# Second attention: row tiles visited in twos

### What is the reference?

```python
def _L1_xattn_ref(query, key, value, mask, wq, wk, wv, wo):
    q = (query @ wq).reshape(bs, s, 32, 128).transpose(0, 2, 1, 3)
    k = (key @ wk).reshape(bs, s, 8, 128).transpose(0, 2, 1, 3)
    v = (value @ wv).reshape(bs, s, 8, 128).transpose(0, 2, 1, 3)
    q = _rope(q)
    k = _rope(k)
    qg = q.reshape(bs, 8, 4, s, 128)
    scores = jnp.einsum('bhgqd,bhkd->bhgqk', qg, k) / scale
    masked = jnp.where(mask[:, None, None].astype(bool), scores, -1000000000.0)
    w = jax.nn.softmax(masked, axis=-1)
    out = jnp.einsum('bhgqk,bhkd->bhgqd', w, v)
    out = out.reshape(bs, 32, s, 128).transpose(0, 2, 1, 3).reshape(bs, s, 32 * 128)
    return out @ wo

x = x + jnp.tanh(g_xattn[1]) * _L1_xattn_ref(_layernorm(x), ctx_4096, ctx_4096, mask, wq, wk, wv, wo)
```

### What does the change do?

In the groups with a query projection the loop goes over pairs of tiles: two attends, two transposes, two query projections, two output projections, each two in a row. The accumulators of `attend` hold two tiles each (one 2 KB bank for each half of the rows), and the split into high and low part handles both tiles of a pair in one instruction for each half (`two_high`, `two_low`). The turn of the banks in `order` follows. The last group keeps its loop over single tiles.

```diff
@@ -1100,7 +1100,7 @@
 
         a_ps = att.a_ps
         s_ps = [al.ps("s_ps0", [P, D]), al.ps("s_ps1", [P, D])]
-        o_ps = [al.ps(f"o_ps{b}", [P, GH, SEQ]) for b in range(2)]
+        o_ps = [al.ps(f"o_ps{b}", [P, 2, GH, SEQ]) for b in range(2)]
         s = {n: al.sem(n) for n in (
             "cap0", "wo_hi", "wo_lo",
             "qsw", "qcos", "qsin", "qrot", "score", "cap", "mx", "sub", "expd", "ssum", "srec", "norm",
@@ -1116,8 +1116,8 @@
         AHEAD = 3
         LATE = range(PAIRS - 2, PAIRS)
         order = [("late", t) for t in LATE] + [("q", i) for i in range(AHEAD)]
-        for t in range(PAIRS + 1):
-            order += [("q", t + AHEAD)] * (t + AHEAD < QT) + [("out", t - 1)] * (t > 0)
+        for u in range(0, PAIRS, 2):
+            order += [("q", i) for i in (u + AHEAD, u + AHEAD + 1) if i < QT] + [("out", u), ("out", u + 1)]
         place = {use: n for n, use in enumerate(order)}
 
         def bank(kind, i, first=False):
@@ -1176,7 +1176,14 @@
                     act.wait_ge(s["av"], PAIRS * g + t + 1)
                     after(act, s["wo"], PAIRS * g + max(t - 1, 0))
                     for b in range(2):
-                        act.activation(oh[:, t % 2, :, b], o_ps[b][:], ACT.Copy).then_inc(s["ohi"], 1)
+                        act.activation(oh[:, t % 2, :, b], o_ps[b][:, t % 2], ACT.Copy).then_inc(s["ohi"], 1)
+
+                def two_high(u):
+
+                    act.wait_ge(s["av"], PAIRS * g + u + 2)
+                    after(act, s["wo"], PAIRS * g + u)
+                    for b in range(2):
+                        act.activation(oh[:, :, :, b], o_ps[b][:], ACT.Copy).then_inc(s["ohi"], 2)
 
                 def transposed(t):
                     act.wait_ge(s["t"], PAIRS * g + t + 1)
@@ -1204,20 +1211,24 @@
                         swap(g + 1, i)
                 if not late(g):
                     wo_high(g, woh)
-                for t in range(PAIRS):
-                    if q or t:
-                        out_high(t)
-                    if t + 2 < PAIRS:
-                        transposed(t + 2)
-                    if q and t + AHEAD < QT:
-                        swap(g + 1, t + AHEAD)
-                    if t + AHEAD == QT and q:
-                        act.wait_ge(s["q"], QT * (g + 2))
+                for u in range(0, PAIRS if q else 0, 2):
+                    two_high(u)
+                    if u + 2 < PAIRS:
+                        transposed(u + 2)
+                        transposed(u + 3)
+                    for i in range(u + AHEAD, min(u + AHEAD + 2, QT)):
+                        swap(g + 1, i)
+                    if u + AHEAD + 1 == QT:
                         if wq:
                             att.wq_high(act, g + 2)
                         else:
                             wo_high(g + 1, wqh)
-                    if not q and t >= 3:
+                for t in range(0 if q else PAIRS):
+                    if t:
+                        out_high(t)
+                    if t + 2 < PAIRS:
+                        transposed(t + 2)
+                    if t >= 3:
                         experts.copy(act, xt_ps, t - 3)
                 if not q:
                     for t in range(PAIRS - 3, PAIRS):
@@ -1341,8 +1352,14 @@
                 def out_low(t):
                     for b in range(2):
                         dve.wait_ge(s["ohi"], 2 * (PAIRS * g + t) + b + 1)
-                        dve.tensor_tensor(ol[:, t % 2, :, b], o_ps[b][:], oh[:, t % 2, :, b].bitcast(F32),
+                        dve.tensor_tensor(ol[:, t % 2, :, b], o_ps[b][:, t % 2], oh[:, t % 2, :, b].bitcast(F32),
                                           ALU.subtract).then_inc(s["olo"], 1)
+
+                def two_low(u):
+                    for b in range(2):
+                        dve.wait_ge(s["ohi"], 2 * (PAIRS * g + u) + 2 * b + 2)
+                        dve.tensor_tensor(ol[:, :, :, b], o_ps[b][:], oh[:, :, :, b].bitcast(F32),
+                                          ALU.subtract).then_inc(s["olo"], 2)
 
                 def add(g, t):
                     dve.wait_ge(s["wo"], PAIRS * g + t + 1)
@@ -1379,18 +1396,21 @@
                         normalise(3)
                     if q and i < AHEAD - 1:
                         rotate(g + 1, i)
-                for t in range(PAIRS):
-                    if q or t > 1:
+                for u in range(0, PAIRS if q else 0, 2):
+                    two_low(u)
+                    for i in range(u + AHEAD, min(u + AHEAD + 2, QT + 1)):
+                        rotate(g + 1, i - 1)
+                        if i < QT:
+                            cosine(g + 1, i)
+                    if u not in LATE:
+                        add(g, u)
+                        add(g, u + 1)
+                for t in range(0 if q else PAIRS):
+                    if t > 1:
                         out_low(t)
-                    if q and t + AHEAD <= QT:
-                        rotate(g + 1, t + AHEAD - 1)
-                    if q and t + AHEAD < QT:
-                        cosine(g + 1, t + AHEAD)
-                    if not q:
-                        experts.keep(dve, m_ps, t - 5)
-                    if t and (t - 1 not in LATE or not q):
+                    experts.keep(dve, m_ps, t - 5)
+                    if t:
                         add(g, t - 1)
-                    if not q and t:
                         experts.moments(dve, x_all, s["x"], PAIRS * g, t - 1)
                         experts.apply(dve, x_all, t - 1)
                 if not q:
@@ -1460,11 +1480,12 @@
                                                      start=True, stop=True)
                     last.then_inc(s["score"], 1)
                 def attend(t):
-                    pe.wait_ge(s["pt"], PAIRS * g + t + 1)
-                    after(pe, s["olo"], 2 * (PAIRS * g + t))
+                    if not q or t % 2 == 0:
+                        pe.wait_ge(s["pt"], PAIRS * g + t + (2 if q else 1))
+                        after(pe, s["olo"], 2 * (PAIRS * g + t))
                     for b in range(2):
                         r = slice(b * SEQ, b * SEQ + SEQ)
-                        last = pe.matmul(o_ps[b][:].rearrange("p h q -> p (h q)"), vr[r, t, :], PT[r, t, :],
+                        last = pe.matmul(o_ps[b][:, t % 2].rearrange("p h q -> p (h q)"), vr[r, t, :], PT[r, t, :],
                                          start=True, stop=True)
                     last.then_inc(s["av"], 1)
 
@@ -1474,7 +1495,7 @@
                     if t == 0:
                         pe.wait_ge(s["wo_lo"], GH * g + GH)
                     wait_bank(g, kind, t, q)
-                    pe.wait_ge(s["olo"], 2 * (PAIRS * g + t) + 2)
+                    pe.wait_ge(s["olo"], 2 * (PAIRS * g + (t + 1 - t % 2 if q or kind == "late" else t)) + 2)
                     three_passes(pe, bank("out", t)[:], lambda h: (oh[:, t % 2, h].rearrange("p b q -> p (b q)"),
                                             ol[:, t % 2, h].rearrange("p b q -> p (b q)")),
                                  lambda h: (parts[0][:, h], parts[1][:, h]), GH).then_inc(s["wo"], 1)
@@ -1499,15 +1520,24 @@
                 if q:
                     project_q(g + 1, AHEAD - 1)
                 pe.wait_ge(s["v_in"], 16 * g + 16)
-                for t in range(PAIRS):
+                for u in range(0, PAIRS if q else 0, 2):
+                    attend(u)
+                    attend(u + 1)
+                    if u + 2 < PAIRS:
+                        transpose(u + 2)
+                        transpose(u + 3)
+                    for i in range(u + AHEAD, min(u + AHEAD + 2, QT)):
+                        project_q(g + 1, i)
+                    if u not in LATE:
+                        project_out(g, u)
+                        project_out(g, u + 1)
+                for t in range(0 if q else PAIRS):
                     attend(t)
                     if t + 2 < PAIRS:
                         transpose(t + 2)
-                    if q and t + AHEAD < QT:
-                        project_q(g + 1, t + AHEAD)
-                    if t and (t - 1 not in LATE or not q):
+                    if t:
                         project_out(g, t - 1, parts=parts)
-                    if not q and t >= 3:
+                    if t >= 3:
                         experts.transpose(pe, ident, xt_ps, t - 3)
                         experts.logits(pe, m_ps, t - 4)
                 if not q:
```

### What does the profiler show before the change?

One profiled execution on the slowest core, in us unless ns is written; L12 is line 12 of the kernel. 1 busy time (PEld: TensorE's weight loads), 2 busy tenths in 40 slices (PEclk: granted clock), 3 DMA queues, 4 the chain that ended last, 5 costly groups with the idle time before them and its releaser, 6 DMA issues. The chain is left out here.

```text
span 846.2 us, 16470 instructions
## 1 busy us (share of the span) xinstructions
PE 775.2 (92%) x6160; PEld 573.4 (68%) x6160; DVE 567.2 (67%) x976; ACT 363.2 (43%) x710; POOL 317.5 (38%) x246
## 2 busy tenths in 40 slices
PE   6899999999988998789989999999999999999895
PEld 3676677677674556567767767767777677677683
DVE  4787777769662675684684774864955946837866
ACT  6646555574643322353353343243343433533321
POOL 2744653555351331543352352433423423513010
PEclk9999999999999999989999999999999999999996
DMA  7522202201115310021210310210300301100002
GB/s 287 174 81 75 72 9 68 74 29 45 50 51 139 113 50 21 1 75 50 101 51 1 99 50 0 99 50 0 134 14 30 119 0 50 50 0 26 1 1 101
DMA packets 35412, 51.65 MB, mean 61 GB/s; under 512 B 5676, under 2 KB 17964, under 8 KB 35380
## 3 DMA queue, kind: packets, MB, share of 16 engines
q1 hardware_dynamic: 35235, 50.93, 18.4%
q10 hardware_dynamic: 144, 0.29, 0.1%
HBM read 40.73 MB, written 10.49 MB: 61 GB/s over the span
## 5 line engine op out<-in xcount | busy, mean ns | idle before, releaser
L1243 POOL TENSOR_TENSOR g_qsw<-g_qsw,att_sinq 128x512 f32<-128x512 f32 x64 | 82.5, 1293 | 190.1 <-ACT g_qsw L1161 190.1
L87 PE MATMUL att_a_ps<-att_xTh,att_wql 128*128 128x512 f32 x256 | 106.5, 416 | 15.7 <-DVE g_qcos L1292 11.1
L1161 ACT ACTIVATE g_qsw<-att_a_ps 64x512 f32<-64x512 f32 x128 | 75.8, 592 | 97.6 <-PE att_a_ps L87 80.4
L1292 DVE TENSOR_TENSOR g_qcos<-att_a_ps,att_cosq 128x512 f32<-128x512 f32 x64 | 44.1, 689 | 85.9 <-ACT g_qsw L1161 85.8
L87 PE MATMUL att_a_ps<-att_xTh,att_wqh 128*128 128x512 f32 x256 | 100.4, 392 | 0.0
L87 PE MATMUL att_a_ps<-att_xTl,att_wqh 128*128 128x512 f32 x256 | 100.4, 392 | 0.0
L87 PE MATMUL att_a_ps<-g_woh,g_ol 128*128 128x512 f32 x224 | 90.6, 404 | 0.0
L87 PE MATMUL att_a_ps<-g_woh,g_oh 128*128 128x512 f32 x224 | 88.7, 396 | 0.0
L87 PE MATMUL att_a_ps<-g_wol,g_oh 128*128 128x512 f32 x224 | 88.3, 394 | 0.0
L1179 ACT ACTIVATE g_oh<-g_o_ps 128x256 fp32r<-128x256 f32 x128 | 42.1, 381 | 98.0 <-PE g_o_ps L1467 97.7
L1350 DVE SCALAR_TENSOR_TENSOR all_x_all<-att_a_ps,all_small,all_x_all 128x512 f32<-128x512 f32 x64 | 47.9, 749 | 50.9 <-PE att_a_ps L87 50.9
(11 more groups left out here) (185 smaller groups left out, 1674.6 us busy)
## 6 DMA issues: line engine op xcount, KB each, us to landing
att_wq_land<-in_wq SPq DMA_DIRECT2D x8, 1024.0 KB, 7.0
att_wo_land<-in_wo SPq DMA_DIRECT2D x8, 1024.0 KB, 5.2
k_scratch<-a_krot SPq DMA_DIRECT2D x8, 512.0 KB, 2.6
v_scratch<-a_vrow SPq DMA_DIRECT2D x8, 512.0 KB, 3.6
att_kT<-k_scratch SPq DMA_DIRECT2D x8, 512.0 KB, 5.0
att_vr<-v_scratch SPq DMA_DIRECT2D x8, 512.0 KB, 3.3
a_ctx_t<-in_ctx SPq DMA_DIRECT2D x8, 256.0 KB, 3.7
a_land<-in_wk SPq DMA_DIRECT2D x8, 256.0 KB, 3.9
```

The lines of the kernel that those rows point to most:

```text
L87: last = pe.matmul(out, w, m, start=(k == 0 and n == 0), stop=(k == k_steps - 1 and n == 2))
L1161: act.activation(qsw[h:h + 64, i % 2], bank("q", i, first)[64 - h:128 - h, :], ACT.Copy)\
L1243: pool.tensor_tensor(t, t, sinq[:].rearrange("p (o q) -> p o q", o=1).broadcast_to([P, D // SEQ, SEQ]), ALU.mult).then_inc(s["qsin"], 1)
L1292: dve.tensor_tensor(qcos[:, i % 2].rearrange(per_seq, q=SEQ), bank("q", i, first)[:].rearrange(per_seq, q=SEQ), cosq[:].rearrange("p (o q) ...
```

### What were the times without the change?

| | before |
|---|---|
| median of 3 executions | 847.52 us (847.06 to 847.94) |
| profiled execution: time, span | 848.11 us, 846.2 us |
| mean granted TensorE clock | 0.973 of full speed |
| TensorE (PE) busy | 775.2 us, 92% |
| VectorE (DVE) busy | 567.2 us, 67% |
| ScalarE (ACT) busy | 363.2 us, 43% |
| GpSimd (POOL) busy | 317.5 us, 38% |
| ScalarE copy PSUM to SBUF 128x256, L1179; exponential 128x512, L1172 | 381 ns; 632 ns |
| ScalarE swap 64x512, L1161 (two for a query tile) | 592 ns |
| VectorE low part 128x256, L1344; addition 128x512, L1350; cosine 128x512, L1292 | 418 ns; 749 ns; 689 ns |

### Faster or slower?

New time over old: 0.9925, so faster.

The change made the kernel faster: 841.21 us (840.23 to 842.51, four executions) against 847.73 us (847.06 to 848.12), a ratio of 0.9925 with a 95% interval of 0.9908 to 0.9942.

The account below looks back on a forecast made before the run. TensorE was taken to set the pace in group bodies, VectorE at heads. Savings of 5.9 to 8.4 us less 5.3 us given back made -0.6 to -3.1 us, likeliest -2.0: 845.5 us, range 842.5 to 849.0.

Parts of the forecast that it names:

- about 0.21 us is the price of leaving a run and entering the next: TensorE, group body: of an attend visit's 0.84 us, 0.63 us is the attend; each merge removes the remaining 0.21 us.
- two attends in a row at 2 x 0.63 us: TensorE, group body: adjacent attends each keep their full 0.63 us, so merging eight visits into four saves 0.84 us a group.
- the second attend fills faster: TensorE, group body: a merge then saves perhaps 0.3 us instead of 0.21 us, 1.2 us a group.
- The other way that the forecast named: TensorE, body: entry price belongs to each attend, merging saves nothing, 5.3 us at heads remain: 852.8 us; chance of slower 0.22.
- The give-back at the head: VectorE, group head: tile 7's parts come with tile 6's, first score limit 0.75 us later, 5.3 us over seven groups.
- I add no new wait: Projection banks: one run between uses, 2.8 us, against 1.2 us of swaps and 0.7 us of cosine, so no added wait.

### Why was the prediction wrong in its size?

The change was forecast to take 2.0 us off (range 842.5 to 849.0 us) and took off 6.5 us, to 841.21 us. The direction was right, and so were the two places: TensorE gains in the body of each group (from the third query projection to the next scores), VectorE gives some of it back at the head (from the scores to the third query projection). The price in the body was half of what it is, and put on the long runs of projection products instead of on the attends. The terms are these.

- **The main cause: TensorE enters and leaves the 64-row `attend` products half as often.** A single attend between two runs of 128x512 products costs 0.84 us, two in a row cost 1.27 us: 0.43 us for each attend and 0.41 us for going in and out. The change has four such entries a group instead of eight, and from the third query projection to the next scores a group fell from 41.00 to 39.41 us, 1.59 us. With the two attends of a pair separated by a transpose, in the same merged visit, a pair's visit took 2.02 us, what two single visits take, and the kernel was no faster than the one before (847.9 us against 846.6 us). With the attends adjacent and the transposes moved into the middle of the query projections a group took 58.63 us, against 58.46 us with the change and 59.46 us before. So it is the adjacency of the attends that pays, not the number of visits. Parting three pairs of four made the body 1.10 us longer, and visiting the last pair singly 0.41 us; together they are 1.51 of the 1.59 us (the parts of the gain were measured one by one, and do not add up to better than 0.1 us).
- **The step that failed: "about 0.21 us is the price of leaving a run and entering the next", with two attends in a row at 2 x 0.63 us.** Two in a row take 1.07 us from the first start to the next product, and not 1.26 us. The 0.21 us were the attend's visit less the 0.63 us from the attend's start to the next product's start. But those 0.63 us hold about 0.2 us of the way out of the attend products as well. The price of an entry and exit is 0.41 us, and four of them are 1.6 us a group instead of the forecast 0.84 to 1.2 us. The forecast did allow that "the second attend fills faster", with 0.3 us; the row of a single attend could not show how much. The other way that the forecast named, that the price belongs to each attend and merging saves nothing, was right about what is paid for; but two adjacent attends pay once.
- **The give-back at the head: the sign was right, the size too large (3.7 us instead of 5.3).** VectorE got the low parts of two tiles after the last attend, in two instructions of 686 ns; its first limit of the scores came 0.64 us later after their first product (2.07 against 1.43 us), and the third query projection 0.59 us later, where 0.75 us was forecast. With the last two tiles visited singly the head went back from 19.05 to 18.47 us and the body grew by 0.41 us: at the last pair, merging costs more than it brings, by 0.17 us a group.
- **"I add no new wait": right for groups 1 to 6, wrong for group 0.** The forecast looked at the two PSUM banks that the projections share. In group 0 the first output projection waits 1.8 us for GpSimd, which finishes the low part of the output weights 31.1 us after the group's first score product with the change as before it, and the second one waits 0.6 us for a bank. The body of group 0 gained 0.43 us where those of the others gained 1.59 us. With query and output projections alternating the wait for GpSimd was 4.4 us, group 0 3.5 us longer than with the change, and the kernel no faster than the one before (846.9 against 846.6 us).
- **What mattered little in groups 1 to 6.** Two like projections in a row are worth 0.2 us a group (58.64 against 58.46 us with the projections alternating). The larger split instructions are worth nothing in the body (39.40 us with splits of single tiles, 39.41 us with the change).

The sum by the trace: 6 x 1.59 + 0.43 = 10.0 us gained in the bodies (0.43 us in group 0, whose head to that point did not change), 6 x 0.59 + 0.2 = 3.7 us given back in the heads of groups 1 to 6 and in the last group, 6.2 us in all. The 0.2 us of the last group are less than it differs between the seven traces (74.7 to 75.8 us). The forecast had 5.9 to 8.4 us of gain and 5.3 us of give-back; so 1.6 us of the miss lie in the give-back and the rest in the gain.

Where the 0.41 us arise can be read from the weight loads, why they arise is not shown. In a run, and for transposes inside a run, TensorE begins to load the next product's weights about 0.23 us ahead of it, while the product before still runs. On the way into the attends and out of them the load begins only when the product itself starts; on the way in that is 0.33 us after the start of the run's last product. The attends use half of the array's rows for each product (64*128 in the trace), the runs and transposes all of them (128*128), and transposes broke a run almost for free. The Trainium skill, "TensorEngine Tiling (Array Packing)", section Tiling Modes (Key Properties), states that a change of tiling mode drains TensorE; it gives no time. The traces agree with it: 0.41 us for the two changes of an attend between runs, and no weights loaded ahead across them. That a transpose's 128x128 float32 product differs from a run's in kind and size but not in the rows used, and costs no such price, speaks for it too; a product of 64 rows run in place of the transpose, or an attend with all rows filled, was not tried, so the cause stays open.

### What carries over to other kernels?

Price a break in a TensorE stream by comparing one visit with two adjacent ones: the spacing of starts inside a single visit hides half of the price. Put small products that use part of the array next to each other; here it mattered far less where the full-array products stood. When several tiles are merged, consider leaving the last one single if another engine has to work it off at a point where that engine sets the pace; here that was worth 0.17 us a group, too little to show in the kernel's time.

### What was not expected of the hardware?

Going from full-array products to 64-row products and back cost 0.41 us of TensorE's time each time, as much as an attend itself (0.43 us). A block of four 128x128 transposing instructions inside a run of 128x512 products cost 0.43 us, and its first instruction started 0.23 us after the run's last, at the run's own spacing. Its weights were loaded from the start of the run's last product on; those of the attends only from the attends' own start.
